# Three cross attentions with wider products; in two of them scores in one product from split, transferred operands

### What is the reference?

```python
# L1: heads of 8, softmax over the 77 context rows
scores = einsum('bhqd,bhkd->bhqk', qh, kh) / sqrt(8)
attn = softmax(scores); x = einsum('bhqk,bhkd->bhqd', attn, vh)
# L3: the same with a mask, and a softmax with one extra column of zero
attn = where(mask, neg, einsum('bhnd,bhmd->bhnm', q, k) * scale)
attn = softmax(pad(attn, one zero column))[..., :-1]
```

### Which lines change?

In all three cross attentions, products of 77 columns or 77 rows become products of 128, over neighbouring or zeroed data: the scores' M, the values' K and the mask's K and M. Buffers that these now read in full are zeroed at the start.

In l1x and l3x GpSimd splits the queries and keys into an FP32R part and the FP32R remainder. SyncE's queue writes the parts to DRAM and reads them back as blocks of 24 rows (8 high, 8 low, 8 high for queries; high, high, low for keys), 25 with a row for the maxima, which another transfer brings from MTc. The back's two products become one, 25 rows deep, in FP32R. The operands lie in the memory of RA, so the weights of the last stage's experts (w1g, w2g) are loaded in the self attention, one expert's part a step, in place of in l1x. In the program order the last two steps of the front of these units come earlier, and the first of the back later. Signals that only order the new work are left out below.

```diff
-        RA = sb("RA", 8192)
+        with nc.sbuf_tensor("RA", [128, 8192], F32) as RAt:
+            RA = RAt
+        RR = sb("RR", 8192, F32R)
...
+        zq1 = [nc.dram_tensor(f"zq1{n}", (16, 24, 512), F32, kind="Internal").ap() for n in range(2)]
+        zk1 = [nc.dram_tensor(f"zk1{n}", (16, 25, CK), F32, kind="Internal").ap() for n in range(2)]
...
+        QP1 = [RR[:, 2048 * n:2048 * n + 2048] for n in range(2)]
+        KP1 = RR[:, 6912:8192]
+        QHL = [STG[:, 0:512], STG[:, 512:1024]]
+        KHL = [KN[:, 0:CK], KN[:, 512:512 + CK]]
...
-                            m = mm(e, PS[:, j, 0:308], mkb[0:NK, 512 * b + 128 * t:512 * b + 128 * t + 128], negI[0:NK, 0:308], False, True)
+                            m = mm(e, PS[:, j, 0:308], mkb[:, 512 * b + 128 * t:512 * b + 128 * t + 128], negI[:, 0:308], False, True)
...
-                    m = mm(e, PS[32 * j:32 * j + 32, 0, :], vall[0:NK, b, 4 * r + j, :], slot[aslots.of(weighed, i, r, j)][0:NK, :])
+                    m = mm(e, PS[32 * j:32 * j + 32, 0, :], vall[:, b, 4 * r + j, :], slot[aslots.of(weighed, i, r, j)])
...
                 for r in range(4):
+                    M = NK if (b, r) == (3, 3) else 128
+                    if not a.expo:
+                        w.wait_ge(*kr1.at("k", a.n0, 3))
+                        w.wait_ge(*ld["l1"].all())
+                        w.wait_ge(*mq[i % 2].at("x", i, 3))
                     for j in range(4):
                         w.wait_ge(*banks.take_at(4 + j, expd, i, r, j))
-                        mm(e, PS[0:NK, 4 + j, :], a.km[32 * j:32 * j + 32, b, r, :], Q[32 * j:32 * j + 32, r * a.nq // 4, :], True, False)
-                    for j in range(4):
-                        m = mm(e, PS[0:NK, 4 + j, :], SEL[32 * j:32 * j + 32, r, 0:NK], MTc[i % 2][32 * j:32 * j + 32, :], False, not a.mask)
-                        if not a.mask:
+                        if a.expo:
+                            mm(e, PS[0:M, 4 + j, :], a.kmw[32 * j:32 * j + 32, 308 * b + NK * r:308 * b + NK * r + M], Q[32 * j:32 * j + 32, r * a.nq // 4, :], True, False)
+                        else:
+                            m = mm(e, PS[0:M, 4 + j, :], KP1[32 * j:32 * j + 25, CK * r + NKP * b:CK * r + NKP * b + M],
+                                   QP1[i % 2][32 * j:32 * j + 25, 512 * r:512 * r + 512], True, not a.mask)
+                            if not a.mask:
+                                m.then_inc(*scored(i, r, j))
+                    if a.expo:
+                        for j in range(4):
+                            m = mm(e, PS[0:M, 4 + j, :], SEL[32 * j:32 * j + 32, r, 0:M], MTc[i % 2][32 * j:32 * j + 32, :], False, True)
                             m.then_inc(*scored(i, r, j))
                     if a.mask:
                         for j in range(4):
-                            m = mm(e, PS[0:NK, 4 + j, :], negI[0:NK, 0:NK], mkb[0:NK, 512 * b:512 * b + 512], False, True)
+                            m = mm(e, PS[0:M, 4 + j, :], negI[:, 0:M], mkb[:, 512 * b:512 * b + 512], False, True)
...
+            e.memset(VB[64:128, 0:2048], 0.0)
...
+            def ahead(i):
+                kind, b = units[i]
+                yield
+                yield
+                if att[kind].expo:
+                    return
+                Q = queries_at(i)[:, 0, :]
+                w.wait_ge(*qact.at(i, 0))
+                w.wait_ge(*(qw1[(i - 1) % 2].at(i - 1 if i != 20 else 11, 2) if i > 8 else (None, 0)))
+                e.tensor_copy(QHL[0], Q).then_inc(*split("qhi", i))
+                w.wait_ge(*split.at("qhi", i))
+                e.tensor_tensor(QHL[1], Q, QHL[0].bitcast(F32), ALU.subtract).then_inc(*split("qlo", i))
+            def prepare(a):
+                if a.expo:
+                    return
+                yield
+                yield
+                w.wait_ge(*kact.at(a.n0, 0))
+                w.wait_ge(*(kw1.at("k", 1, 2) if a.n0 == 2 else (None, 0)))
+                e.tensor_copy(KHL[0], CX[:, 9120:9120 + CK]).then_inc(*split("khi", a.n0))
+                w.wait_ge(*split.at("khi", a.n0))
+                e.tensor_tensor(KHL[1], CX[:, 9120:9120 + CK], KHL[0].bitcast(F32), ALU.subtract).then_inc(*split("klo", a.n0))
+                yield
...
+            e.memset(PT[:, 0:4096], 0.0).then_inc(*pinit("pt"))
+            e.memset(negI[:, :], 0.0)
+            e.memset(mkb[:, :], 0.0).then_inc(*pinit("mkb"))
...
+                elif kind != "l0x":
+                    if i > 8:
+                        queries(i)
+                    yield
+                    yield from idle(3)
+                    if i > 8:
+                        subtrahends(i)
+                    yield
+            def queries(i):
+                w.wait_ge(*qw1[i % 2].at(i, 2))
+                w.wait_ge(*(scored.at(before[i], 3, 3) if before[i] >= 8 else e0.at("d", 2 * NT0 - 1)))
+                w.wait_ge(*down0.at(7))
+                for j in range(4):
+                    e.dma_start(QP1[i % 2][32 * j:32 * j + 24, :].rearrange("p (r c) -> p r c", r=4).bitcast(F32),
+                                zq1[i % 2][4 * j:4 * j + 4, :, :].rearrange("r p c -> p r c")).then_inc(*qr1[i % 2](i, j))
+            def subtrahends(i):
+                w.wait_ge(*mtc.at(i))
+                w.wait_ge(*qr1[i % 2].at(i, 3))
+                for j in range(4):
+                    e.dma_start(QP1[i % 2][32 * j + 24:32 * j + 25, :].rearrange("o (r c) -> o r c", r=4).bitcast(F32),
+                                MTc[i % 2][32 * j:32 * j + 4, :].bitcast(F32)).then_inc(*mq[i % 2]("x", i, j))
+            def ahead(i):
+                yield
+                yield
+                if units[i][0] == "l0x":
+                    return
+                z = zq1[i % 2]
+                w.wait_ge(*(qr1[i % 2].at(before[i], 3) if before[i] >= 8 else (None, 0)))
+                w.wait_ge(*split.at("qhi", i))
+                e.dma_start(z[:, 0:8, :], QHL[0].bitcast(F32)).then_inc(*qw1[i % 2](i, 0))
+                e.dma_start(z[:, 16:24, :], QHL[0].bitcast(F32)).then_inc(*qw1[i % 2](i, 1))
+                w.wait_ge(*split.at("qlo", i))
+                e.dma_start(z[:, 8:16, :], QHL[1].bitcast(F32)).then_inc(*qw1[i % 2](i, 2))
+            def keys(n):
+                z = zk1[n - 1]
+                w.wait_ge(*split.at("khi", n))
+                e.dma_start(z[:, 0:8, :], KHL[0].bitcast(F32)).then_inc(*kw1("k", n, 0))
+                e.dma_start(z[:, 8:16, :], KHL[0].bitcast(F32)).then_inc(*kw1("k", n, 1))
+                w.wait_ge(*split.at("klo", n))
+                e.dma_start(z[:, 16:24, :], KHL[1].bitcast(F32)).then_inc(*kw1("k", n, 2))
+                w.wait_ge(*kw1.at("k", n, 2))
+                w.wait_ge(*(scored.at(11, 3, 3) if n == 2 else ld["l1"].all()))
+                for j in range(4):
+                    e.dma_start(KP1[32 * j:32 * j + 25, 0:4 * CK].rearrange("p (r c) -> p r c", r=4).bitcast(F32),
+                                z[4 * j:4 * j + 4, :, :].rearrange("r p c -> p r c")).then_inc(*kr1("k", n, j))
...
+                w.wait_ge(*scored.at(23, 3, 3))
+                if s < 8:
+                    load("l3f", w1g[:, s, :], A["l3_w1"][s])
+                else:
+                    load("l3f", w2g[:, s - 8, :, :], A["l3_w2"][s - 8].rearrange("(c p) n -> p c n", p=128))
...
+                elif name == "l1k":
+                    keys(1)
+                elif name == "l1q":
+                    queries(8)
+                    subtrahends(8)
...
-                    for b in range(NB):
-                        w.wait_ge(*down0.at(4 + b))
-                    load("l3f", w1g, A["l3_w1"].rearrange("e p n -> p e n"))
-                    load("l3f", w2g, A["l3_w2"].rearrange("e (c p) n -> p e c n", p=128))
...
+                    streams.append((front(i), ([0.03, 0.25, 0.5, 0.73, 0.9] if placed_at(i) else [0.03, 0.25, 0.5, 0.75, 0.95]) if cross(i) else FRONT[units[i][0]]))
...
-                    streams.append((back(i - 1), [0.06, 0.31, 0.38, 0.56, 0.63, 0.81, 0.84]))
+                    streams.append((back(i - 1), [0.1, 0.31, 0.38, 0.56, 0.63, 0.81, 0.84] if placed_at(i - 1) else [0.06, 0.31, 0.38, 0.56, 0.63, 0.81, 0.84]))
```

More of the change, by code:

```diff
@@ L260, in program @@
         KM = [CX[:, 4096 + 1232 * n:4096 + 1232 * n + 1232].rearrange("p (b r k) -> p b r k", b=4, r=4) for n in range(2)]
+        KMw = [CX[:, 4096 + 1232 * n:4096 + 1232 * n + 1232] for n in range(2)]
         MTc = [KB[:, 2464 + 512 * n:2976 + 512 * n] for n in range(2)]
         MXc = [KB[:, 3488 + 512 * n:4000 + 512 * n].rearrange("p (t c) -> p t c", t=4) for n in range(2)]
+        QP1 = [RR[:, 2048 * n:2048 * n + 2048] for n in range(2)]
+        KP1 = RR[:, 6912:8192]
+        QHL = [STG[:, 0:512], STG[:, 512:1024]]
+        KHL = [KN[:, 0:CK], KN[:, 512:512 + CK]]
         SEL = KB[:, 4512:5024].rearrange("p (r k) -> p r k", r=4)
@@ L352, in __init__ @@
                 self.rows = [msk[:, 36 + r % 2:37 + r % 2] if expo else msk[:, 32 + r:33 + r] for r in range(4)]
```

(32 more changed lines are left out.)

### Where does the old version spend its time?

One profiled execution on the slowest core, in us unless ns is written; L12 is line 12 of the kernel. 1 busy time (PEld: TensorE's weight loads), 2 busy tenths in 40 slices (PEclk: granted clock), 3 DMA queues, 4 the chain that ended last, 5 costly groups with the idle time before them and its releaser, 6 DMA issues.

```text
span 1107.7 us, 15554 instructions
## 1 busy us (share of the span) xinstructions
PE 878.1 (79%) x5734; PEld 493.0 (45%) x5734; DVE 598.4 (54%) x1614; ACT 400.0 (36%) x687; POOL 225.9 (20%) x228
## 2 busy tenths in 40 slices
PE   4788875987785777559589789975889888886987
PEld 2334443653432343347357434332334334432887
DVE  5445645433535544444463354548687888772543
ACT  2343323332232322111132242331666666555323
POOL 1100060325133122124421000021000100004344
PEclk8799886998886877569799899996999999986989
DMA  9900011222032600031201100020312121003443
GB/s 286 299 28 1 1 36 41 68 81 70 24 124 64 191 26 23 31 88 37 65 2 35 45 1 1 1 85 30 96 40 78 39 90 40 27 20 125 151 152 118
DMA packets 56369, 76.35 MB, mean 69 GB/s; under 512 B 8318, under 2 KB 35070, under 8 KB 55608
## 3 DMA queue, kind: packets, MB, share of 16 engines
q1 hardware_dynamic: 50984, 66.08, 19.1%
q0 software_dynamic: 5312, 9.29, 2.7%
HBM read 46.76 MB, written 31.65 MB: 71 GB/s over the span
## 4 chain that ended last, share of the span: by engine, by line
PE 54%; DVE 21%; issue 10%; ACT 4%; DMA 4%; POOL 3%; SPq 2%; another core or an unknown queue 2%; POOLq 0%; DVEq 0%; ACTq 0%
PE PS L183 46%; DVE KB L1998 6%; DVE KB L1600 2%; PE PS L666 2%; DVE Ht L1514 1%; DVE st L1501 1%; POOL RB L2297 1%; SPq L2359 1%; PE PS L674 1%; DVE ON L1667 1%; DVE OT L1642 1%; DMA QB<-KB 1%; POOL dbuf L2217 1%; POOL ve L2190 1%
## 5 line engine op out<-in xcount | busy, mean ns | idle before, releaser
L1998 DVE TENSOR_REDUCE KB<-PS 128x2 fp32r<-128x1024 f32 x128 | 154.3, 1221 | 36.2 <-PE PS L183 34.9
L1277 ACT ACTIVATE PT<-PS 77x512 f32<-77x512 f32 x192 | 98.2, 591 | 170.4 <-PE PS L183 170.4
L183 PE MATMUL PS<-CX 32*77 32x512 f32 (+2 forms) x896 | 124.8, 564 | 22.6 <-DVE OT L1642 10.5
L2190 POOL TENSOR_TENSOR ve<-ve,nh 128x4 f32<-128x4 f32 x40 | 41.4, 1034 | 439.6 <-DVE ve L1509 439.4
L1600 DVE TENSOR_REDUCE KB<-PS 128x16 fp32r<-128x1232 f32 x48 | 69.1, 1440 | 73.0 <-PE PS L183 73.0
L1433 ACT ACTIVATE PT<-PS 128x1024 f32<-128x1024 f32 x74 | 75.7, 1024 | 54.8 <-PE PS L183 52.3
L183 PE MATMUL PS<-QB,KB 64*128 64x512 f32 x256 | 62.2, 482 | 30.2 <-DVE KB L1998 19.5
L183 PEld LDWEIGHTS PS<-CX 32*128 32x128 f32 (+1 forms) x896 | 47.9, 189 | 67.0 <-issue 18.6
L183 PE MATMUL PS<-KB,QB 64*128 64x512 f32 x256 | 66.5, 520 | 5.7 <-DVE KB L1998 4.7
L183 PE MATMUL PS<-PT,RB 128*32 128x256 f32 x592 | 60.1, 414 | 4.3 <-ACT PT L1433 4.3
L183 PE MATMUL PS<-PT,VB 77*32 77x512 f32 x384 | 56.7, 666 | 7.1 <-DVE KB L1600 5.5
(11 more groups left out here) (330 smaller groups left out, 1561.9 us busy)
## 6 DMA issues: line engine op xcount, KB each, us to landing
S<-RA SPq DMA_DIRECT2D x20, 256.0 KB
QB<-zq SPq DMA_DIRECT2D x16, 256.0 KB, 2.7
KB<-zk SPq DMA_DIRECT2D x64, 64.0 KB, 2.4
dbuf<-in_c_fill SPq DMA_DIRECT2D x1, 2580.0 KB, 22.3
RB<-d SPq DMA_DIRECT2D x10, 256.0 KB
o<-CX SPq DMA_DIRECT2D x10, 256.0 KB, 2.4
CX<-RA SPq DMA_DIRECT2D x10, 256.0 KB
RA<-in_l_w SPq DMA_DIRECT2D x1, 2304.0 KB, 10.6
```

Of the source, the lines that this page charges most:

```text
L183: return e.matmul(o, l, r, start=first, stop=last, skip_group_check=True)
L1277: e.activation(slot[s][0:NK, :], PS[0:NK, 4 + j, :], ACT.Exp, bias=0.0, scale=a.scale).then_inc(*expd(i, r, j))
L1998: e.tensor_reduce(o, PS[:, k:k + 2, :], AX, ALU.max).then_inc(*rmax("s", s, t, p2))
L2190: e.tensor_tensor(ve[:, 8 * par + 4:8 * par + 8], ve[:, 8 * par:8 * par + 4], nh[:, :], ALU.pow).then_inc(*rstd(*key))
```

### How long did it take before?

| what | value |
| --- | --- |
| time, median of 3 runs | 1114.85 us |
| profiled execution, time / span | 1109.56 / 1107.7 us |
| TensorE busy / granted clock, whole span | 878.1 us (79%) / 0.873 |
| VectorE, ScalarE, GpSimd busy | 598.4, 400.0, 225.9 us |
| chain that ended last, by engine | PE 54%, DVE 21%, issue 10%, ACT 4%, DMA 4% |
| 20 to 140 us (l0x): TensorE busy, clock | 93.2 of 120 us, 0.88 |
| 345 to 380 us (l1x): TensorE busy, clock | 25.6 of 35 us, 0.76 |
| 410 to 440 us (l1x): TensorE busy, clock | 23.4 of 30 us, 0.73 |
| 640 to 665 us (l3x): TensorE busy, clock | 21.0 of 25 us, 1.00 |
| 690 to 720 us (l3x): TensorE busy, clock | 28.0 of 30 us, 1.00 |
| 750 to 1025 us (self attention): TensorE busy, clock | 226.1 of 275 us, 0.90 |

### What happened to the run time?

The edit cost 1.3% of the run time.

The changed kernel took 1129.38 us, median of ten runs (1122.03 to 1132.47); ten runs of the kernel before, beside them, took 1114.94 us (1106.92 to 1124.73). The ratio is 1.0134, with a 95% interval of 1.0103 to 1.0165: slower by 1.3%. The profiled execution after has a span of 1124.0 us, against 1107.7 us. Ratios are taken over fast runs alone, which leaves out any that is more than 1.5% above the fastest of its kernel, so a ratio can differ slightly from that of the medians given.

What follows compares the result with a forecast made beforehand. The prediction took TensorE to bind the stretches that the change touches. Its terms summed as 1114.85 - 15 - 17 - 5 + 8 = 1086 us; it gave 1084 us as likeliest, range 1054 to 1106.

Steps and rivals of the forecast that it cites:

- forecast gain of 37 us: Gains counted before costs: 15 us in l3x, 17 us in l1x, 5 us from wider products.
- The transfers have time: In l1x and l3x, most new transfers have time; 4 us of cost for the two units that start an attention.
- 15 us from the removed products in l3x: In l3x the FP32 group goes, 18.7 us of TensorE time; 15 us of it counted as reaching the end.
- 17 us from the removed products in l1x: In l1x the FP32 group goes, 33.0 us; half counted, 17 us, given gathers, routing and a low clock.
- 5 us from wider products: Wider products cost no more columns; 5 us gained by a better clock in l0x and l1x.
- 2 us for zeroing: Zeroing at the start of the kernel adds 2 us.
- 2 us for the late weights: The last stage's 4 MB of weights now load in the self attention, adding 2 us.
- The way to the other side: TensorE waits for both transfers, 8 x 5 us; weight loads delay self attention, 16 x 1 us; 1134 us; slower 0.10.

### Why was the prediction wrong?

The forecast was 1084 us, and the kernel took 1129.38 us, slower than before by 1.3%. (The forecast's own sum came to 1086; the 2 us between had no reason.) l1x and l3x are the two later cross attentions, of four units each, whose scores became one product.

The main cause of the slowdown is that TensorE waits for the transfer that brings the maxima to the operands, in seven of these eight units: with the transfers kept and the wait alone taken away (the maxima then not subtracted), the ratio to the kernel before fell from 1.0134 to 1.0020 (0.9969 to 1.0072), and without the transfers to 0.9989 (0.9957 to 1.0021). In the trace with the wait alone taken away, l3x got 16.1 us shorter and l1x ended 1.6 us earlier. (Putting back the scores of l1x alone also undoes the loss, ratio 0.9977, with the waits of l3x left: l1x had lost time of its own.) The larger part of the miss of 45 us is another: most of the forecast gain of 37 us was not there even without the wait, above all in l1x.

**"The transfers have time" (4 us counted, for the units that start an attention).** This step failed. I took the landing time of one transfer, 2.4 to 2.7 us, and saw the maxima finished earlier in the order. The wait measured about 13 us (0.0114 of 1112.55 us; by the two intervals an estimate to within 7), and with the transfers 16 us. What I didn't read in the diff is the queue: one queue first issues the next unit's split queries, which depend on GpSimd, and then four transfers of the maxima, one after the other in 2.55 us. The maxima were ready at 675.50 us in one unit of l3x and used at 680.41 us. The four units of l3x waited 4.2, 3.4, 1.7 and 0.7 us (the first is put down to "issue" by the profile, but stands at the same place). The wait costs twice: in that unit the granted clock was 0.95 up to the end of the wait and 0.50 behind it, and the next product with the values took 1.94 us in place of 1.06 us; around the wait of 1.7 us in the next unit it was 1.00 and then 0.72. The Trainium skill, "TensorE: Matmul & The Clock Gate", section "HAM oscillation — how this bites in real kernels", says that waits for transfers between bursts of matmuls bring the clock down so that each burst starts slow. The trace agrees.

The longest wait of all, 11.5 us in the first unit of l1x, looks like the maxima's in the profile, but 8.3 us of it stayed with the maxima left out: TensorE waits there for the queries' trip through DRAM, which I had put into the 4 us. It is no loss against the kernel before, for the next unit's first exponentials started at 352.86 us, against 354.32 us there; without the maxima they started at 347.78 us, so some of this wait may have cost a gain.

**15 us from the removed products in l3x.** Mis-sized. The FP32 products of keys and queries, which the one product replaces, were busy for 18.7 us; I took that as what goes, and counted 15 us of it. But the FP32 group overlaps with the subtracting group on the array, so the two busy times count stretches twice. A step of the kernel before, and a step of the kernel after, both at full clock:

```profile
674.15 1.10 PE L183 MATMUL PS<-CX 32*77 32x512 f32 x8
674.67 0.81 PE L183 MATMUL PS<-KB 32*77 32x512 f32 x4
675.41 1.06 PE L183 MATMUL PS<-mkb,negI 77*77 77x512 bf16 x4
```

```profile
702.65 0.51 PE L183 MATMUL PS<-RR 25*128 25x512 f32 x4
703.09 1.04 PE L183 MATMUL PS<-mkb,negI 128*128 128x512 bf16 x4
```

From the first product to the mask's, 1.26 us became 0.44 us. Sixteen such steps would give 13 us, not 18.7; and without the wait l3x got 6 to 9 us shorter than before (122.9 and 119.7 against 128.7 us), not 15. With the wait it got 7 us longer.

**17 us from the removed products in l1x.** This failed altogether, and by the traces it is the largest part of the miss. I took the FP32 group's busy time, 33.0 us, and counted half. l1x ended 11.6 us later than before, not 17 earlier, and still 6.2 us later with the maxima and their transfers left out (10.0 us with the wait alone taken away). With the removed FP32 product put back as filler, computed and then overwritten, the changed kernel took the same time (ratio 1.0150 against 1.0134). The clock went from 0.77 to 0.60 with the change, in 346 to 446 us, and back to 0.73 with the filler. I had priced the removed group at the low clock of l1x and kept that clock for the rest; but the work that I removed was part of what kept the clock up. In the traces l1x's last exponential started at 457.0 us after the change, 456.9 with the filler, 451.6 without the maxima, and 444.3 with both edits, against 445.4 before: the waits and the low clock each hold it back when the other is gone. That the filler's 7.3 us show in the whole time isn't settled (0.9969 against 0.9989, with intervals that overlap). With the scores of l1x alone put back as before, and the waits of l3x left, the kernel took 1107.01 us (ratio 0.9977): in l1x the one product, as it was built, cost time.

**5 us from wider products.** Not settled, and no row had given the 5 us: the widening alone measured 0.9969 (0.9933 to 1.0005), 3 us, with an interval that reaches above 1.

**2 us for zeroing, 2 us for the late weights.** The zeroing shows where it stands, and then no more: the first exponential of the first attention starts at 43.1 us in place of 40.7, the last at 135.8 in place of 135.6. VectorE's share of the zeroing alone takes 1.76 us there. So the term is about right, and as much came back in the same stage; whether by the wider products isn't shown. For the late weights nothing shows: from the last exponential of l3x to the end of the span it took 361.7 us in place of 366.1.

The way to the other side that I named gave 1134 us: TensorE waiting for both transfers in all eight units for 40 us, and late weights for 16, against the gain of 37. It came nearest in the number, in part by luck. The wait was the right mechanism, but the trace has about 25 us of it, a third of that for the queries in one unit, where no loss was left; the 16 us for the weights were not there; and most of the gain set against them was not there either. I gave this way little because I looked for the price of a transfer and not for what stands ahead of it in its queue.

### What carries over to other kernels?

A transfer that replaces work on the bounding engine is to be priced from the moment its data is ready to the moment it lands, with what its queue issues before it and with each of its own issues; here one that landed 1.85 us after the last issue began took 4.9 us from ready data to use. A wait in the profile is to be followed to the next stage before it is counted: after the longest one here, 11.5 us, the kernel was level with the one before again 30 us later. Busy times of groups that run side by side on the array are not added or removed one by one: take a step's start and end from the timeline. In a stretch where TensorE's clock is already low, removing its work can lower the clock further, so a saving read at the low clock may not exist; putting the work back as filler is a cheap test of that. And two brakes on one stretch can hide each other, so take away both before calling either harmless.

### What did the runs show of the hardware that I had not expected?

- Useless matmuls cost nothing that shows: 128 more recorded FP32 matmuls in l1x left the changed kernel's time where it was (1.0150 against 1.0134, intervals overlapping), with the granted clock at 0.73 in place of 0.60 and the mean product with the values at 728 ns in place of 1014.
- Four rows of transfers, issued one by one on SyncE's queue, took 2.55 us to issue, more than the 1.85 us from the start of the last issue to the product's release:

```profile
676.55 0.63 SPq L2414
...
677.22 0.63 SPq L2414
...
677.90 0.57 SPq L2414
...
678.52 1.85 DMA RR<-KB
```

These are lines of the chain of waits of the kernel after in 671 to 684 us (start, duration, what): three of the four issues, and then the fourth from its issue to its landing.
